# Projection copies on ScalarE, masks on VectorE, and the graph convolution's low parts on GpSimd

## The diff under test

Projection: the copies of the products and of the two columns move from DVE to ACT, each as one instruction for a group where there were two. The eight mask operations move from GpSimd to DVE, behind its last normalising. Maps: the subtraction that makes the low part moves from DVE to GpSimd, which runs it in an unrolled list of 16. In both mixtures the semaphores are kept in a new dictionary; those listed beside the stage's own are no longer cleared and released at its end, and the first mixture allocates none of the kind "stored", which it does not use.

```diff
--- before.py
+++ after.py
@@ -279,7 +279,7 @@
                 return ps[:, 4 + 2 * i + k // 2, k % 2 * PW:(k % 2 + 1) * PW]
 
             def columns(i, at, n):
-                return [ps[:, 4 + 2 * i + b, 0:2 * PW].rearrange("p (k c) -> p k c", c=PW)[:, :, at:at + n] for b in range(2)]
+                return ps[:, 4 + 2 * i:6 + 2 * i, 0:2 * PW].rearrange("p b (k c) -> p b k c", c=PW)[:, :, :, at:at + n]
             s = semaphores(nc, ctx, "prj", NORM_SEMS + " w_in adj_in wa wa_sb hT_ready projected Wh_out")
             block = ctx.enter_context(nc.Block())
 
@@ -293,9 +293,6 @@
             @block.gpsimd
             def _(pool):
                 pool.memset(Wh[:, :, P:VW], 1.0)
-                pool.wait_ge(s["adj_in"], 16)
-                for t in range(NT):
-                    pool.tensor_scalar(mask[:, t, :], mask[:, t, :], 0.0, MASKED, ALU.is_equal, ALU.mult)
 
             @block.tensor
             def _(pe):
@@ -326,12 +323,18 @@
                         act.wait_ge(s["transposed"], done(g))
                         act.wait_ge(s["projected"], g - 1 if not isinstance(g, int) else max(g - 1, 0))
                         act.copy(hT[par][:, :], psT(par)).then_inc(s["hT_ready"], 1)
-
-                rounds(act, c.GROUPS, 1, body)
+                    if wanted(2):
+                        act.wait_ge(s["projected"], g - 1)
+                        at = (g - 2) * GT
+                        act.copy(s12[:, :, :].rearrange("p t c -> p (t c)")[:, ds(at * 2, GT * 2)].rearrange("p (b k c) -> p b k c", b=2, k=2), columns(par, P, 2))
+                        act.copy(Wh[:, :, :].rearrange("p t d -> p (t d)")[:, ds(at * VW, GT * VW)]
+                                 .rearrange("p (b k d) -> p b k d", b=2, k=2)[:, :, :, 0:P], columns(par, 0, P)).then_inc(s["Wh_out"], 1)
+
+                act.sem_inc(s["Wh_out"], 2)
+                rounds(act, c.GROUPS, 2, body)
 
             @block.vector
             def _(dve):
-                dve.sem_inc(s["Wh_out"], 2)
                 dve.wait_ge(s["wa"], 1)
                 dve.wait_ge(s["w_in"], 48)
                 dve.tensor_copy(W[:, P:PW], ps[:, 2, 0:2]).then_inc(s["wa_sb"], 1)
@@ -339,16 +342,11 @@
                 def body(g, par, wanted):
                     if wanted(0):
                         normalise_group(dve, c, xn, s, g, par)
-                    if wanted(2):
-                        dve.wait_ge(s["projected"], g - 1)
-                        for half, (wh, ss) in enumerate(zip(columns(par, 0, P), columns(par, P, 2))):
-                            at = (g - 2) * GT + 2 * half
-                            dve.tensor_copy(s12[:, :, :].rearrange("p t c -> p (t c)")[:, ds(at * 2, 4)].rearrange("p (k c) -> p k c", k=2), ss)
-                            last = dve.tensor_copy(Wh[:, :, :].rearrange("p t d -> p (t d)")[:, ds(at * VW, 2 * VW)]
-                                                   .rearrange("p (k d) -> p k d", k=2)[:, :, 0:P], wh)
-                        last.then_inc(s["Wh_out"], 1)
-
-                rounds(dve, c.GROUPS, 2, body)
+
+                rounds(dve, c.GROUPS, 0, body)
+                dve.wait_ge(s["adj_in"], 16)
+                for t in range(NT):
+                    dve.tensor_scalar(mask[:, t, :], mask[:, t, :], 0.0, MASKED, ALU.is_equal, ALU.mult)
 
         with ExitStack() as ctx:
             def sb(name, shape, n=1):
@@ -567,15 +565,9 @@
                 @block.vector
                 def _(dve):
                     dve.sem_inc(s["y_ready"], 2)
-                    dve.sem_inc(s["lo_ready"], 2)
                     dve.wait_ge(s["maps_in"], len(loads) * 16)
                     for v in y0:
                         dve.memset(v[:, 1:B + 1, N:SLOT].bitcast(F32), 0.0)
-
-                    def half_graph(g, par):
-                        return ds((g - par) * (SLOT // 2) + SLOT + par * GN, GN)
-
-                    flat = [v[:, :, :].rearrange("p b n -> p (b n)") for v in y0]
 
                     def body(g, par, wanted):
                         was = 1 - par
@@ -586,12 +578,17 @@
                             dve.wait_ge(s["lo_ready"], before(g - 2))
                             dve.tensor_tensor(y[par][:, :].rearrange("p (k d) -> p k d", k=GT), ps[:, 2 + par, :].rearrange("p (k d) -> p k d", k=GT),
                                               bg[0][:, :].unsqueeze(1).broadcast_to([P, GT, P]), ALU.add).then_inc(s["y_ready"], 1)
-                        if wanted(3):
-                            dve.wait_ge(s["hi_ready"], done(g - 3))
-                            at = half_graph(g - 3, was)
-                            dve.tensor_tensor(flat[1][:, at], y[was][:, :], flat[0][:, at].bitcast(F32), ALU.subtract).then_inc(s["lo_ready"], 1)
-
-                    rounds(dve, GROUPS, 3, body)
+
+                    rounds(dve, GROUPS, 2, body)
+
+                @block.gpsimd
+                def _(pool):
+                    pool.sem_inc(s["lo_ready"], 2)
+                    flat = [v[:, :, :].rearrange("p b n -> p (b n)") for v in y0]
+                    for g in range(GROUPS):
+                        pool.wait_ge(s["hi_ready"], done(g))
+                        at = slice((g // 2 + 1) * SLOT + g % 2 * GN, (g // 2 + 1) * SLOT + (g % 2 + 1) * GN)
+                        pool.tensor_tensor(flat[1][:, at], y[g % 2][:, :], flat[0][:, at].bitcast(F32), ALU.subtract).then_inc(s["lo_ready"], 1)
 
                 @block.scalar
                 def _(act):
@@ -1206,8 +1203,8 @@
                        "listed split_hi split_lo biases_out turned x_hi_ready x_lo_ready up u_ready uhi_ready ulo_ready down y_ready y_turned goal_ready to_ready back_ready raw_in0 raw_in1 table_out0 table_out1 "
                        + " ".join(f"rows_in{i}" for i in range(NX)) + " " + " ".join(f"w_in{i}" for i in range(NW))
                        + " first_in second_in both_in out_ready " + " ".join(f"made_in{i}" for i in range(NM)))
-        s.update({n: nc.alloc_semaphore(f"{L}_{n}") for n in [f"went{i}" for i in range(len(PARTS))] + [f"sent{i}" for i in range(NY)]
-                  + [f"stored{i}" for i in range(NT)]})
+        s = {**s, **{n: nc.alloc_semaphore(f"{L}_{n}") for n in [f"went{i}" for i in range(len(PARTS))] + [f"sent{i}" for i in range(NY)]
+                     + [f"stored{i}" for i in range(0 if affine else NT)]}}
         block = ctx.enter_context(nc.Block())
         HALF = E // 2
         sources = (c.ins[f"L{d.layer}_W1"].rearrange("e p h -> p e h"), c.ins[f"L{d.layer}_W2"].rearrange("e p c d -> p e (c d)"))
```

## The computation

```python
# attention layer: x is (8, 1024, 128), adj (1024, 1024) of zeros and ones
h = layernorm(x)
Wh = h @ W                       # the projection
s1, s2 = Wh @ a1, Wh @ a2        # two more columns
e = leaky_relu(s1[:, :, None] + s2[:, None, :])
e = where(adj == 0, -inf, e)     # the mask
x = x + softmax(e) @ Wh
x = x + mixture0(layernorm(x))
# graph convolution
h = layernorm(x)
h = relu(adj @ (h @ Wg0 + bg0))  # h @ Wg0 + bg0 is the map
h = relu(adj @ (h @ Wg1 + bg1))
x = x + lstm_windows(h)
x = x + mixture1(x)
```

## Baseline

| | before |
|---|---|
| median of 3 runs | 1785.12 us (1784.94 to 1786.31) |
| profiled execution, its time | 1785.1 us |
| its span | 1783.4 us |
| granted TensorE clock, mean | 0.867 |
| busy: PE, DVE, ACT, POOL | 72%, 64%, 50%, 47% |
| projection: first normalising, start of the last copy | 30.25 us, 70.57 us |
| projection, one group on PE near 48 us: weight loads of the transposes, of the products | 0.42 us, 0.97 us |
| first mask starts on GpSimd | 40.27 us |
| maps: first normalising | 736.30 us |
| convolution after the maps: first operation | 776.03 us |

### Its profile

The page is one execution under the profiler, slowest core; times in us unless marked ns, Lnnn a source line. Parts: engine busy times, 40 slices in busy tenths (PEclk is TensorE's granted clock), DMA queues, the critical chain, the costliest instruction groups (busy, mean ns, idle before and its releaser), DMA issues. The chain is left out here.

```text
span 1783.4 us, 24920 instructions
## 1 busy us (share of the span) xinstructions
PE 1292.7 (72%) x7424; PEld 1133.2 (64%) x7424; DVE 1137.1 (64%) x3007; ACT 897.9 (50%) x1519; POOL 835.5 (47%) x826
## 2 busy tenths in 40 slices
PE   2599995446656740379989769989955249999967
PEld 2499995334545530368878659888944237888847
DVE  6878884665646636643322497788776567777744
ACT  1388892115646633332222476666721117777746
POOL 1888881777777775100000010122004777777761
PEclk9899996557989985699999899999965559999988
DMA  5499600444656636011010499700003656888837
GB/s 193 106 271 269 141 1 25 124 129 150 194 158 186 190 100 202 30 36 35 24 48 24 121 270 270 173 1 1 1 19 123 210 182 201 260 258 259 251 119 273
DMA packets 243796, 250.96 MB, mean 141 GB/s; under 512 B 18400, under 2 KB 213728, under 8 KB 238048
## 3 DMA queue, kind: packets, MB, share of 16 engines
q1 hardware_dynamic: 224224, 207.59, 42.5%
q0 software_dynamic: 19456, 41.98, 6.6%
HBM read 125.18 MB, written 124.34 MB: 140 GB/s over the span
## 5 line engine op out<-in xcount | busy, mean ns | idle before, releaser
L987 POOL CAST ls_w_hi<-ls_raw 128x256 fp32r<-128x256 f32 (+1 forms) x10 | 6.1, 607 | 404.5 <-DMA ls_raw<-in_WhhT 285.4
L1340 POOL DMA_INDIRECT rows_out<-L1ex_back,L1ex_to x156 | 155.4, 996 | 54.5 <-issue 46.8
L1340 POOL DMA_INDIRECT rows_out<-L0ex_back,L0ex_to x156 | 156.8, 1005 | 47.6 <-issue 46.7
L404 POOL TENSOR_TENSOR att_e<-att_e,att_q 128x1024 f32<-128x1024 f32 x64 | 150.5, 2373 | 31.2 <-ACT att_e L462 31.2
L1333 POOL DMA_INDIRECT rows_in<-L1ex_made,L1ex_pos x128 | 130.1, 1016 | 57.1 <-issue 38.7
L1333 POOL DMA_INDIRECT rows_in<-L0ex_made,L0ex_pos x128 | 126.0, 984 | 58.1 <-issue 38.7
L1512 ACT ACTIVATE L1ex_u<-L1ex_ps,L1ex_wt 128x512 f32<-128x512 f32 x156 | 107.5, 689 | 58.4 <-PE L1ex_ps L1416 51.1
L1416 PE MATMUL L1ex_ps<-L1ex_x_hi,L1ex_wt 128*128 128x512 f32 x312 | 130.5, 419 | 5.1 <-DVE L1ex_x_lo L1671 3.7
L1087 PE MATMUL ls_ps<-gc_y_hi,ls_w_hi 128*128 128x344 f32 (+2 forms) x334 | 111.9, 335 | 28.8 <-ACT ls_go L1020 18.2
L1679 DVE TENSOR_TENSOR L1ex_u_lo<-L1ex_u,L1ex_u_hi 128x512 fp32r<-128x512 f32 x156 | 108.4, 695 | 36.1 <-ACT L1ex_u_hi L1514 30.8
L512 PE MATMUL att_ps<-att_Wh,att_pT 128*128 128x129 f32 x1024 | 126.2, 276 | 2.7 <-ACT att_pT L481 2.7
(11 more groups left out here) (343 smaller groups left out, 3968.9 us busy)
## 6 DMA issues: line engine op xcount, KB each, us to landing
rows_in<-unused_row SPq DMA_DIRECT2D x16, 4224.0 KB, 36.8
L1ex_wt<-split_weights SPq DMA_DIRECT2D x39, 1028.0 KB, 7.2
L0ex_wt<-split_weights SPq DMA_DIRECT2D x39, 516.0 KB
L0ex_rows<-rows_in SPq DMA_DIRECT2D x39, 264.0 KB, 2.9
L1ex_rows<-rows_in SPq DMA_DIRECT2D x39, 264.0 KB, 3.5
L0ex_made<-rows_out SPq DMA_DIRECT2D x16, 512.0 KB, 7.8
gc_adj<-in_adjT SPq DMA_DIRECT2D x16, 512.0 KB, 3.6
split_weights<-L1ex_wt SPq DMA_DIRECT2D x8, 1024.0 KB, 7.7
```

The lines of the kernel that those rows point to most:

```text
L404: pool.tensor_tensor(e[i % NE][:, :], e[i % NE][:, :], q[i % NQ][:, :], ALU.add).then_inc(s["e_ready"], 1)
L987: pool.tensor_copy(w_hi[w][:, cols], raw[w][:, cols]).then_inc(s["next_hi"], 1)
L1340: pool.indirect_dma_start(d.made[:, :], bass.IndirectOffsetOnAxis(to[j % NY][:, k:k + 1], 0), back[:, j % NY, k * P:(k + 1) * P], None).th ...
```

## Expected

DVE was taken to set each group's step in the projection and the maps, so time saved there comes off the span: 1785.1 - 12 (projection) - 4 (maps) = 1769 us, range 1763 to 1777.

## Measured

Faster: a run takes 0.53% less time than it did.

The changed kernel takes 1775.95 us (median of 5 runs, 1773.88 to 1778.49) where the kernel before took 1785.12 (5 runs, 1783.73 to 1786.31). That is 9.2 us less by the medians. The ratio is 0.9947, 95% interval 0.9935 to 0.9959.

A forecast was written before the change was run, and what follows sets the result against it.

The forecast's parts named there:

- The first term: Projection: masks off GpSimd and copies off DVE cut the step from 2.46 to an estimated 1.45 us; gain 12 us.
- the second: Maps: DVE's step falls from 2.22 to 1.75 us, worth 7 us, less 3 for stretched normalising; gain 4 us.
- the prediction's likeliest case: Whole kernel: 12 us gained in the projection and 4 in the maps, giving 1769 us; faster by over 0.2%: 0.95.
- The step of 1.45 us and the end near 58.5 us: Projection: estimated step of a group with ACT and PE carrying the work, and the end of DVE's eight masks.
- The masks on DVE: Projection, behind DVE's last group: 0.6 us for 1024 columns, 5 us for eight masks, ending near 58.5 us.
- The rival of one column a cycle, 9 us: Projection: the eight masks on DVE would take 9 us and the gain would be 8.5; no chance given.
- GpSimd's stretch of the normalising in the maps: Maps: GpSimd's low parts stretch DVE's normalising as the masks did, taken at 0.2 us a group, 3 us.
- The 1.75 us without the low part: Maps: DVE's step once the low part is gone, from 2.22 us, worth 7 us over 15 steps.
- The slower side: Strongest slower way, 1796 us: maps lose 11 us, the projection gains nothing; chance of slower 0.02.
- The first mechanism: Maps, slower side: GpSimd's subtraction shuts DVE out for its whole 1.2 us; step 2.9 us, 11 us lost.

## Review

### Why the prediction was right, and where it was not

The prediction was 1769 us within 1763 to 1777, as 12 us won in the projection and 4 in the maps. The measured 1775.95 lies near the upper end of that range. The first term held and the second did not: the whole gain is the projection's, and the maps lost 1.2 us. That the time fell inside although one of its two terms had the wrong sign is owed to the 8 us that the range left above the forecast, and that is luck: no part of the prediction's likeliest case had the maps lose time.

- **The main cause.** With the projection's edits alone the kernel took 0.9926 (0.9903 to 0.9949) of the time before, and with the full change 0.9947 (0.9935 to 0.9959). In the trace of the full change the attention, the stage behind the projection, starts at 59.01 us in place of 71.32, 12.3 us earlier. Before, a step cost DVE 2.46 us on average while GpSimd made the masks. With the masks alone moved it cost 1.96 us, so 0.5 us was the stretch that the masks put on the normalising, and the rest was the normalising and the copies. After the change the copies are on ACT and the masks behind the last group on DVE, and PE, with 1.44 us of weight loads a group, sets a step of 1.48.
- **The step of 1.45 us and the end near 58.5 us** came out at 1.48 and 58.7. The last copy, forecast near 57.5, ended at 58.6, together with the masks. ACT's copy of the products took 0.61 us and that of the columns 0.17; 0.59 and 0.2 had been taken.
- **The masks on DVE** were taken at 0.6 us each, 5 us in all, read from a 128x64 operation with constants at 194 ns. They took 4.90 us. The rival of one column a cycle, 9 us, falls. By the Trainium skill, page "VectorE: DVE Perf Modes", section "Mode 2×_2P — use both read ports for one tensor", such an operation from SBUF to SBUF makes two fp32 results a cycle. The 4.90 us for eight times 1024 columns agree: that is 0.61 us for each, where two of DVE's TENSOR_TENSOR of 1024 columns take 2.36 us.
- **Neither move is worth much alone**, which the prediction did not say. With the masks alone on DVE the attention started at 69.40 us, 1.9 earlier (ratio 1.0001, 0.9986 to 1.0016): the step fell to 1.96 us, but 4.9 us of masks came behind the last copy. With the copies alone on ACT it started at 70.42, 0.9 earlier (ratio 0.9997, 0.9982 to 1.0012): ACT was done at 60.3 us and waited 10 us for GpSimd's masks. Together they bring 12.3.
- **The step that failed: GpSimd's stretch of the normalising in the maps, taken at 0.2 us a group, 3 us in all.** It cost 7.0 us. The prediction had a step of 1.75 us, plus the 0.2. Measured were steps of 2.54 us at the start and 2.06 later, 2.18 on average, against 1.70 without the stretch: 0.48 us a step. The 0.2 had no sum behind it. It was meant to be what the masks do, and under the masks a step had grown from 2.0 us to 2.46.
- **How a subtraction holds DVE, and a mask does not.** Each of the 11 normalising instructions that were held up beside the 16 subtractions ended 0.08 or 0.09 us behind the end of a subtraction, whenever it had begun; the longest took 1284 ns, as long as a subtraction (1.28 us). GpSimd's masks, of 3.63 us, held a normalising up at their two ends: one that began in the first 0.15 us of a mask or in its last 1.05 us took up to 1125 ns, and those that began 0.8 to 2.4 us into a mask took 0.33 us.
- **What the stretch cost.** With the normalising done by SCALAR_TENSOR_TENSOR with one operand in PSUM, and all else as in the full change, no normalising lasted over 349 ns, the step was 1.70 us on average and the maps took 36.2 us in place of 43.25. The instruction and the place of its operand changed together, so no run says which of the two frees DVE. So taking the low part off DVE was worth 5.9 us by itself (42.1 - 36.2), where 7 had been forecast, and the shut-out cost 7.0, where 3 had been. The Trainium skill, page "SBUF — State Buffer", section "Who interferes with whom", says that DVE in a mode that uses both ports and GpSimd exclude each other for a whole instruction, and that a DVE operation with at most one SBUF input outside those modes does not contend. The runs agree for GpSimd's subtraction. For its masks they differ: those lasted 3.63 us and the longest normalising beside them 1.13, and the measurement decides.
- **The step of the maps before.** The prediction added 1.11 + 0.61 + 0.61 us for a step that the trace has at 2.22; the parts make 2.33, as the recorded times of neighbouring instructions on DVE overlap a little. Over all 15 steps the average was 2.14 us. The 1.75 us without the low part was nevertheless close to the 1.70 measured once nothing held DVE up.
- **A second term was left out.** The last low parts now run on GpSimd at 1.28 us in place of 0.68, and one sum waits 1.06 us for them. From the start of the last sum to the end of the last low part it is 2.68 us where it was 2.07: 0.6 us.
- **The slower side**, 1796 us, had DVE shut out for the whole of each subtraction and ACT's copies queueing in the projection. The first mechanism is what happened, but not its price of a 2.9 us step and 11 us lost: DVE has other work during part of each subtraction, the step was 2.18 us and the maps lost 1.2. The second was not seen: ACT stayed idle for 13.6 us of the stage. No run took the new dictionary of semaphores alone; the stretches with the two mixtures in them came out 0.8 us shorter and 0.9 us longer.

### What to carry to other kernels

When two engines both reach the end of a stage within a microsecond or two, price the moves of both together: here one alone brought 1.9 us, the other 0.9, and both 12.3. Before moving work to GpSimd, look at what DVE does beside it: here its fp32 TENSOR_SCALAR from SBUF to SBUF stood still until GpSimd's TENSOR_TENSOR ended, and a SCALAR_TENSOR_TENSOR with one operand in PSUM did not, at the same time for each instruction and 0.25 us once for filling PSUM. Work moved off the engine that sets the step pays only as far as its new place does not hold that engine.

### What the runs showed of the hardware

- GpSimd's instructions hold DVE unequally. A TENSOR_TENSOR of 128x512 (1.28 us) stretched a DVE TENSOR_SCALAR from SBUF to 1284 ns and held it until its own end. A TENSOR_SCALAR of 128x1024 (3.63 us) stretched one to 1125 ns at most before the change, and to 1156 with the copies alone on ACT. In both of these traces it did so at its two ends alone: one that began with it took 1.11 us, one that began in its last 1.08 us ended 0.08 to 0.15 us behind it, and those that began from 0.8 to 2.4 us into it took 0.33 to 0.35 us. A TENSOR_SCALAR of 128x128 (0.55 us) began 0.02 us ahead of a DVE TENSOR_SCALAR of 128x64 in three traces and made it 315 or 316 ns; in the four traces where DVE's began 0.08 us ahead it took 194 to 196.
- In the loops over 128 columns, DVE's TENSOR_SCALAR from SBUF (four in 1.11 us) and its SCALAR_TENSOR_TENSOR with an operand in PSUM (four in 1.11 us) cost the same. Over 1024 columns a TENSOR_SCALAR with two constants takes 0.61 us (0.6 ns a column), and DVE's TENSOR_TENSOR of that size 1.2 us.
- The same mask operation takes 3.63 us on GpSimd and 0.61 on DVE (4.90 us for eight).
- With nothing edited there, the first mixture took some 11 us longer in the profiled executions of the two runs with the projection alone and the copies alone than in the others. Its cause stays open. The profiled executions with the maps alone (1784.61 us) and the masks alone (1780.54) lacked the 11 us and were the fastest of their ten and eleven, of which the others took 1790.8 us or more; so it may well be what separates the kernel before on that chip (1794.46 us) from the same kernel on the first (1785.12), but no trace of it on that chip shows this. Those runs are judged by their ratios and by the stretches that were edited.
